# The last stretch with M = Wk Wq^T, k' = x M and raw x in place of q, and the first layer's transposes and weight semaphores

## The edit

q k^T = (xn Wq + bq)(xn Wk + bk)^T is computed as k' xn^T + e, with k' = xn M + u, M = Wk Wq^T, u = Wq bk, and e a scalar for each key, xn Wk bq + bq.bk, added to the scores by a matmul over one row. M is computed once at the start of the stretch from transposed weights. A block has 17 slots: 8 for k', 1 for e, 8 for v. x^T of four blocks is kept, and serves as the queries. The scores of tile j stand at slot 12 + 4 (j mod 4) counted from the start of the tile's own block, and its product with v one slot later. In the first layer, the transposes of x of the next window stand one slot later, and each of the three QKV weights has a semaphore of its own.

```diff
     Wq = np.asarray(inputs["L0_attn_W_qkv"], np.float32)
+    wt = np.stack([Wq[:, 0:D].T, Wq[:, D:2 * D].T, Wq[:, 2 * D:]])
     p["W_qkv"] = np.ascontiguousarray(
-        Wq.reshape(8, 128, 3, D).transpose(2, 1, 0, 3).reshape(3, 128, 8 * D))
+        wt.reshape(3, 8, 128, D).transpose(0, 2, 1, 3).reshape(3, 128, 8 * D))
...
-P1H_AT = {7: 0, 8: 1, 10: 2, 11: 3, 15: 4, 16: 5, 18: 6, 19: 7}
+P1H_AT = {8: 0, 9: 1, 11: 2, 12: 3, 16: 4, 17: 5, 19: 6, 20: 7}
...
+NGB = 17
 PV_AT = {}
 S_AT = {}
-for _tc in range(NTC):
-    _tiles = [j for j in range(_tc * 4 - 2, _tc * 4 + 2) if j >= 0] + ([30, 31] if _tc == 7 else [])
-    for _i, _j in enumerate(_tiles):
-        S_AT[_tc * 24 + 17 + _i if _i < 4 else 176 + 4 * _i + 4] = _j
-        PV_AT[(_tc + 1) * 24 + 4 * _i] = _j
-NG = 9 * 24 + 12
+for _j in range(32):
+    S_AT[NGB * (_j // 4) + 12 + 4 * (_j % 4)] = _j
+    PV_AT[NGB * (_j // 4) + 13 + 4 * (_j % 4)] = _j
+NG = NGB * NTC + 20
...
-    xnT = [at(f"xnT{i}", [128, NKC, 512], BF16, R2 + 49152 + 8192 * i) for i in range(2)]
-    qT3 = at("qT3", [128, NKC, 768], BF16, R2 + 65536)
+    xnT = [at(f"xnT{i}", [128, NKC, 512], BF16, R2 + off)
+           for i, off in enumerate((49152, 57344, 0, 8192))]
+    one = at("one", [128, 384], BF16, R2 + 16384)
+    erow = at("erow", [128, 768], BF16, R2 + 17152)
+    Mt = at("Mt", [128, NKC, D], BF16, R2 + 65536)
     assert R2 + 77824 == o
-    kT3 = at("kT3", [128, NKC, 768], BF16, o)
-    v3 = [at(f"v3_{i}", [128, D], BF16, o + 12288 + 2048 * i) for i in range(8)]
+    kT3 = at("kT3", [128, NKC, 768], BF16, o + 4096)
+    v3 = [at(f"v3_{i}", [128, D], BF16, o + 16384 + 2048 * i) for i in range(6)]
+    bqk = at("bqk", [128, NKC, 2], BF16, 65600 + 3776)
+    bpr = at("bpr", [128, NKC], F32, 65600 + 3808)
+    bps = at("bps", [128, 1], F32, 65600 + 3840)
+    bpb = at("bpb", [128, 2], BF16, 65600 + 3872)
+    ub = at("ub", [128, NKC], F32, 65600 + 3904)
+    we = at("we", [128, NKC], BF16, 65600 + 3936)
+    eb = at("eb", [128, 1], F32, 65600 + 4000)
...
-    d_const, ini, d_l1, d_wqs, d_Wf = [
-        sem(n) for n in ("d_const", "ini", "d_l1", "d_wqs", "d_Wf")]
+    d_const, ini, d_l1, d_wqs = [
+        sem(n) for n in ("d_const", "ini", "d_l1", "d_wqs")]
+    d_Wf = [sem(f"d_Wf{i}") for i in range(3)]
...
+        sp.wait_ge(pe_m, 17)
+        for tc in range(2, 4):
+            sp.dma_start(out=xnT[tc][:], in_=dr["xnTd"][tc]).then_inc(d_xn3[tc], 16)
         for G in range(NG):
-            tc, g = divmod(G, 24)
-            if g == 4 and 1 <= tc < NTC - 1:
-                sp.wait_ge(pe_q3, tc * 24)
-                sp.dma_start(out=xnT[(tc + 1) % 2][:], in_=dr["xnTd"][tc + 1]
-                             ).then_inc(d_xn3[(tc + 1) % 2], 16)
+            tc, g = divmod(G, NGB)
+            if g == 9 and 1 <= tc and tc + 3 < NTC:
+                sp.wait_ge(pe_bs, 4 * tc)
+                sp.dma_start(out=xnT[(tc + 3) % 4][:], in_=dr["xnTd"][tc + 3]
+                             ).then_inc(d_xn3[(tc + 3) % 4], 16)
...
-            pl.dma_start(out=flat(t), in_=dr["wqkv"][0, r]).then_inc(d_Wf, 16)
+            pl.dma_start(out=flat(t), in_=dr["wqkv"][0, r]).then_inc(d_Wf[r], 16)
...
-            pe.wait_ge(d_Wf, 48)
+            pe.wait_ge(d_Wf[r], 16)
...
+        pe.wait_ge(d_W3[0], 64)
+        pe.wait_ge(d_W3[1], 64)
+        for q in range(16):
+            pe_m3(pe, q)
+        pe_b3(pe)
         for G in range(NG):
-            tc, g = divmod(G, 24)
+            tc, g = divmod(G, NGB)
             if tc < NTC:
                 pe_proj(pe, tc, g)
             if G in PV_AT:
@@ -863,26 +883,54 @@
             if G in S_AT:
                 pe_s3(pe, S_AT[G])
 
+    def pe_m3(pe, q):
+        kc, h = divmod(q, 2)
+        if q >= 6:
+            pe.wait_ge(v_m, q - 5)
+        for d in range(NKC):
+            mm = pe.matmul(out=PS[:, q % 6, :], lhsT=W3[:, 1, d, kc * 128:(kc + 1) * 128],
+                           rhs=W3[:, 0, d, h * 512:(h + 1) * 512],
+                           start=(d == 0), stop=(d == NKC - 1))
+        mm.then_inc(pe_m, 1)
+
+    def pe_b3(pe):
+        pe.wait_ge(v_b, 2)
+        for r in range(2):
+            for m in range(NKC):
+                for d in range(NKC):
+                    pe.matmul(out=PS[:, 6, 16 * r + 2 * m:16 * r + 2 * m + 2],
+                              lhsT=W3[:, r, d, m * 128:(m + 1) * 128], rhs=bqk[:, d, :],
+                              start=(d == 0), stop=(d == NKC - 1))
+        pe.matmul(out=PS[0:1, 6, 32:34], lhsT=bpb[:, 0:1], rhs=ones_m[:, 0:2],
+                  start=True, stop=True).then_inc(pe_m, 1)
+
     def pe_proj(pe, tc, g):
-        r, m = divmod(g, 8)
-        n = tc * 24 + g
-        if m == 0 and tc == 0:
-            pe.wait_ge(d_W3[r], 64)
+        n = tc * NGB + g
+        if g == 9 and tc == 0:
+            pe.wait_ge(d_W3[2], 64)
+        if g == 8 and tc == 0:
+            pe.wait_ge(v_set, 4)
         if g == 0:
-            pe.wait_ge(d_xn3[tc % 2], 16 * (tc // 2 + 1))
+            pe.wait_ge(d_xn3[tc % 4], 16 * (tc // 4 + 1))
+            if tc == 0:
+                pe.wait_ge(v_m, 16)
         if n >= 3:
-            tcp, gp = divmod(n - 3, 24)
-            if gp < 16:
-                pe.wait_ge(a_q3, tcp * 16 + gp + 1)
+            tcp, gp = divmod(n - 3, NGB)
+            if gp < 9:
+                pe.wait_ge(a_q3, tcp * 9 + gp + 1)
             else:
-                pe.wait_ge(v_v3, tcp * 8 + gp - 15)
+                pe.wait_ge(v_v3, tcp * 8 + gp - 8)
+        m = g - 9
         for kc in range(NKC):
-            if r < 2:
-                mm = pe.matmul(out=PS[:, n % 3, :], lhsT=W3[:, r, kc, m * 128:(m + 1) * 128],
-                               rhs=xnT[tc % 2][:, kc, :], start=(kc == 0), stop=(kc == NKC - 1))
+            if g < 8:
+                mm = pe.matmul(out=PS[:, n % 3, :], lhsT=Mt[:, kc, g * 128:(g + 1) * 128],
+                               rhs=xnT[tc % 4][:, kc, :], start=(kc == 0), stop=(kc == NKC - 1))
+            elif g == 8:
+                mm = pe.matmul(out=PS[0:1, n % 3, :], lhsT=we[:, kc:kc + 1],
+                               rhs=xnT[tc % 4][:, kc, :], start=(kc == 0), stop=(kc == NKC - 1))
             else:
                 mm = pe.matmul(out=PS[:, n % 3, :],
-                               lhsT=xnT[tc % 2][:, kc, (m // 2) * 128:(m // 2) * 128 + 128],
+                               lhsT=xnT[tc % 4][:, kc, (m // 2) * 128:(m // 2) * 128 + 128],
                                rhs=W3[:, 2, kc, (m % 2) * 512:(m % 2) * 512 + 512],
                                start=(kc == 0), stop=(kc == NKC - 1))
         mm.then_inc(pe_q3, 1)
@@ -890,19 +938,26 @@
     def pe_s3(pe, jj):
         nb3 = min(3, 32 - jj)
         b0 = jj % 6
-        first = min(nb3, 6 - b0)
-        pe.wait_ge(a_q3, 16 * (min(jj + 2, 31) // 4 + 1))
+        first = min(nb3, 4 - jj % 4)
+        bq = (jj + nb3 - 1) // 4
+        pe.wait_ge(a_q3, 9 * (jj // 4) + 9)
+        pe.wait_ge(d_xn3[bq % 4], 16 * (bq // 4 + 1))
         if jj:
             pe.wait_ge(v_sT, jj)
         if t_before(jj):
             pe.wait_ge(a_si, t_before(jj))
-        for c0, c1, q0 in ((0, first, b0), (first, nb3, 0)):
-            if c0 < c1:
+        for a, e in ((0, first), (first, nb3)):
+            if a < e:
+                xq = xnT[((jj + a) // 4) % 4]
+                q0 = ((jj + a) % 4) * 128
                 for kc in range(NKC):
-                    mm = pe.matmul(out=PS[:, 7, c0 * 128:c1 * 128],
-                                   lhsT=kT3[:, kc, b0 * 128:b0 * 128 + 128],
-                                   rhs=qT3[:, kc, q0 * 128:(q0 + c1 - c0) * 128],
-                                   start=(kc == 0), stop=(kc == NKC - 1))
+                    pe.matmul(out=PS[:, 7, a * 128:e * 128],
+                              lhsT=kT3[:, kc, b0 * 128:b0 * 128 + 128],
+                              rhs=xq[:, kc, q0:q0 + (e - a) * 128],
+                              start=(kc == 0), stop=False)
+                mm = pe.matmul(out=PS[:, 7, a * 128:e * 128],
+                               lhsT=erow[0:1, b0 * 128:b0 * 128 + 128],
+                               rhs=one[0:1, 0:(e - a) * 128], start=False, stop=True)
         mm.then_inc(pe_bs, 1)
 
...
+        act.wait_ge(v_set, 4)
         for G in range(NG):
-            tc, g = divmod(G, 24)
-            if tc < NTC and g < 16:
+            tc, g = divmod(G, NGB)
+            if tc < NTC and g < 9:
                 act_q3(act, tc, g)
...
     def act_q3(act, tc, g):
-        n = tc * 24 + g
-        r, m = divmod(g, 8)
+        n = tc * NGB + g
         b0 = (tc * 4) % 6
-        dst = qT3 if r == 0 else kT3
         act.wait_ge(pe_q3, n + 1)
         if g == 0 and tc:
             act.wait_ge(pe_bs, tc * 4 - 2)
         first = min(4, 6 - b0)
-        for c0, c1, q0 in ((0, first, b0), (first, 4, 0)):
-            if c0 < c1:
-                ev = act.activation(out=dst[:, m, q0 * 128:(q0 + c1 - c0) * 128],
```

(49 more changed lines are left out.)

## The computation

```python
xn = layernorm(x)
# band attention, the last stretch of the kernel
q, k, v = split(xn @ W_qkv + b_qkv, 3)          # 1024 columns each
scores = q @ k.T / sqrt(1024 * 256)
scores *= tril(ones) * (1 - tril(ones, -256))    # band of 256, no softmax
s = layernorm(scores @ v, ln_w, ln_b)
# two layers of local attention (8 heads, windows of 512) and gated FFN, the rest of the kernel
g = silu(ffn(xn, wqkv, wo, w1, w2, ...))
out = x + s * g
```

## The kernel as it stood

| what | value |
|---|---|
| median of 3 runs | 3388.38 us (3384.0 to 3568.58) |
| profiled execution: its own time | 3381.59 us |
| its span (slowest core, core 3) | 3379.9 us |
| spans of the 8 cores | 3366.6 to 3379.9 us |
| mean granted clock | 0.974 to 0.977 |
| PE, DVE, ACT, POOL busy | 92%, 46%, 45%, 18% |

### Profiler output for the unedited kernel

How to read it: one execution, slowest core, us unless ns; L and a number is a source line. 1 busy time by engine, 2 the same in 40 slices (tenths; PEclk the granted TensorE clock), 3 DMA queues, 4 the chain that set the end, 5 groups by cost and what they waited for, 6 DMA issues and landing times.

```text
span 3379.9 us, 47797 instructions; the slowest of 8 cores (3366.6 to 3379.9 us)
## 1 busy us (share of the span) xinstructions
PE 3110.6 (92%) x15626; PEld 1389.4 (41%) x15626; DVE 1543.0 (46%) x2335; ACT 1522.3 (45%) x2163; POOL 592.2 (18%) x649
## 2 busy tenths in 40 slices
PE   3598899999989999999999999999999999999996
PEld 1143334444433444344444444444444444444443
DVE  4443445454545444354444444444444442145656
ACT  3444354453535454434353535353535352164655
POOL 3130303121221304030303030303030300000000
PEclk8699999999999999999999999999999999999997
DMA  5689664737374746544333333333333337222223
GB/s 124 131 185 207 182 165 146 183 124 190 123 174 147 179 157 143 150 128 143 115 135 115 135 116 134 117 133 117 133 118 132 118 101 238 98 73 94 100 78 104
DMA packets 116350, 463.57 MB, mean 137 GB/s; under 512 B 12464, under 2 KB 20784, under 8 KB 108592
## 3 DMA queue, kind: packets, MB, share of 16 engines
q1 hardware_dynamic: 99744, 392.94, 34.9%
q0 software_dynamic: 12336, 52.90, 10.6%
q10 hardware_dynamic: 4032, 14.68, 1.2%
HBM read 470.43 MB, written 72.35 MB: 161 GB/s over the span
## 4 chain that ended last, share of the span: by engine, by line
PE 70%; DVE 9%; ACT 8%; issue 8%; DMA 5%; POOL 0%; DVEq 0%; ACTq 0%; POOLq 0%; SPq 0%
PE ps L670 31%; PE ps L695 9%; PE ps L881 7%; PE ps L778 6%; PE ps L758 4%; PE ps L791 4%; PE ps L884 3%; DVE efd L1320 2%; PE ps L739 2%; DVE o_asm L1301 2%; ACT pT L1030 2%; DMA w2sl<-w 1%; DMA w1sl<-w1s 1%; ACT rl L1041 1%; ACT rl L1040 1%
## 5 line engine op out<-in xcount | busy, mean ns | idle before, releaser
L670 PE MATMUL ps<-h2n,w1sl 128*128 128x512 bf16 x5504 | 1260.1, 383 | 31.3 <-ACT h2n L1070 21.3
L670 PEld LDWEIGHTS ps<-h2n,w1sl 128*128 128x128 bf16 x5504 | 534.6, 99 | 657.6 <-issue 61.6
L778 PE MATMUL ps<-ffn,w2sl 128*128 128x512 bf16 x2816 | 669.9, 381 | 14.0 <-DMA w2sl<-w 12.6
L1226 DVE SCALAR_TENSOR_TENSOR ffn<-ps,c_cols,gel 128x512 bf16<-128x512 f32 x336 | 252.1, 750 | 707.4 <-PE ps L670 547.3
L1012 ACT ACTIVATE gel<-ps,c_cols 128x512 bf16<-128x512 f32 x336 | 230.6, 686 | 443.0 <-PE ps L670 440.7
L778 PEld LDWEIGHTS ps<-ffn,w2sl 128*128 128x128 bf16 x2816 | 261.9, 98 | 332.3 <-issue 61.2
L1030 ACT ACTIVATE pT<-ps,negm 128x1024 bf16<-128x1024 f32 (+3 forms) x312 | 325.6, 1078 | 91.6 <-PE ps L739 91.4
L645 POOL TENSOR_TENSOR efp<-yh,rs 128x512 f32<-128x512 bf16 x48 | 75.9, 1580 | 1459.0 <-DVE nb L1417 1459.0
L586 POOL TENSOR_TENSOR t<-qc,tab 128x512 f32<-128x512 bf16 x128 | 162.6, 1271 | 600.0 <-ACT qc L943 376.4
L881 PE MATMUL ps<-xnT,W 128*128 128x512 bf16 x1024 | 230.8, 379 | 1.2 <-DVE yh L1309 1.2
L1291 DVE TENSOR_TENSOR pT<-pT,c_mask_pf 128x512 bf16<-128x512 bf16 (+1 forms) x312 | 113.5, 364 | 248.7 <-ACT pT L1030 247.6
(11 more groups left out here) (137 smaller groups left out, 3121.3 us busy)
## 6 DMA issues: line engine op xcount, KB each, us to landing
w1sl<-w1s SPq DMA_DIRECT2D x330, 512.0 KB, 3.9
w2sl<-w2s SPq DMA_DIRECT2D x120, 704.0 KB, 4.4
W<-wqks SPq DMA_DIRECT2D x45, 1024.0 KB, 8.7
x<-x SPq DMA_DIRECT2D x32, 512.0 KB, 3.6
out<-x SPq DMA_DIRECT2D x32, 512.0 KB, 2.6
xr<-x ACTq DMA_DIRECT2D x28, 512.0 KB, 5.0
w1sl<-w POOLq DMA_DIRECT2D x22, 512.0 KB, 10.2
w1s<-w1sl SPq DMA_DIRECT2D x22, 512.0 KB, 9.3
```

The source lines that it names most:

```text
L670: mm = pe.matmul(out=PS[:, 2 * (k % 2) + ga, :], lhsT=w1sl[K % 4][:, kc, ga * 128:(ga + 1) * 128], rhs=h2n[:, kc, :], start=(j == 0), stop ...
L778: mm = pe.matmul(out=PS[:, c % 2, :], lhsT=w2sl[C % 2][:, fk, :], rhs=ffn[:, fk, :], start=(fk == 0), stop=(fk == PAIRS - 1))
L1226: dve.scalar_tensor_tensor(out=ffn[:, k, :], in0=PS[:, 2 * (k % 2) + 1, :], scalar=b1_c(s // NW, 1, k), in1=gel[k % 2][:], op0=ALU.add, op ...
```

## Timing with the edit

Change in run time: +0.49%.

| what | before | after |
|---|---|---|
| median of the runs compared | 3386 us | 3404.7 us |
| ratio, with its 95% interval | | 1.0049 (1.0026 to 1.0072) |
| profiled execution: its own time, its span | 3381.6, 3379.9 us | 3404.8, 3403.2 us |
| first matmul of the last stretch, mean of 8 cores | 2902.7 us | 2873.9 us |
| from there to the end, mean of 8 cores | 469.9 us | 520.1 us |

The kernel became half a per cent slower. Behind that stand two movements that nearly cancel: everything ahead of the last stretch is 29 us shorter, and the last stretch is 50 us longer.

What follows compares the result with a forecast made beforehand. TensorE was taken to bound the last stretch. Gains of 97, 8, 20 and 3 us less costs of 28, 10, 6 and 45 gave 39 us; with 5 left for VectorE, about 3354 us, range 3326 to 3382 us.

Steps and rivals of the forecast that it cites:

- the term of the Silu waits: Last stretch, scores in slots 3 and 7: TensorE waits about 3.2 us, two a block over seven blocks, 45 us lost.
- the tail: After the last projection: 49.4 us for six tiles, bound by VectorE's normalisation; three left at 6.7 us each, 20 us saved.
- The sum without Silu waits: Last stretch: the forecast's gains and costs taken together, leaving out the 45 us for scores waiting on the Silu.
- The one-row matmul behind each score: Last stretch: the added row term costs about 0.2 us a score by its columns, 6 us in all.
- The biases: Last stretch: 128 two-column matmuls, each with a weight load of 98 ns, at most 12.6 us, taken as 10.
- The head: Opening: a semaphore for each weight and later transposes give 0 to 6 us, taken as 3 us saved.
- The weights' semaphores: Opening: TensorE waits 5.7 us for the third weight; one semaphore each, with later transposes, should give 3 us.
- The strongest way to the other side: Last stretch: VectorE's mask late in every tile, 32 waits of 3 us and lower clock, 3460 us; slower given 0.03.
- the 5 that were left for VectorE: Last stretch: 5 us held back from the gain because VectorE has 11 instead of 13.6 us for a tile.

## Looking back

### Why the forecast of 3354 us was wrong, where 3405 was measured

The main cause of the measured outcome is the place of the Silu in ScalarE's order. In the last stretch a score may not start before the Silu of the tile before has read the PSUM bank that both use. With the new slots TensorE waited for it 24 times, 72.2 us in all, and its clock fell to 1.2 GHz behind the longer waits of each block. With the Silu moved ahead of the slot's eviction and nothing else changed, the waits fell to 5.5 us, a block of 512 tokens from 59.15 to 44.65 us, the stretch from 520.1 to 413.1, and the kernel from 3405 to 3293 us. The loss was partly hidden by a gain elsewhere: the later transposes of x, alone on the old kernel, took it from 3386 to 3355 us. That the time stayed within 2% of before, as forecast, is luck: the stretch missed its forecast by 81 us and the part ahead of it by 26 us the other way.

- **The step that failed: the term of the Silu waits, two a block at 3.2 us, 45 us in all. The Silu's order cost 107 us (520.1 - 413.1).** The mechanism was foreseen, and so were the fourteen waits that the term counted, for the scores in slots 3 and 7 of a block: they measured 46.7 us of idle time. Two things were not in the term, the waits elsewhere and the clock.
- **The waits elsewhere.** The score in slot 16 was passed over, because no eviction by ScalarE stands in the way there. But the Silu also stands behind the Square of its own tile, and the Square waits for VectorE's sum, which came late behind evictions of v: eight more waits of 1.7 to 2.4 us, 16.7 us. Two waits in the tail, behind the last projection, were 8.9 us. With the Silu moved for slots 3 and 7 alone the kernel took 3320 us, and with the third moved too 3293.
- **The clock: a wait was priced by its idle time alone.** The forecast's sum kept every matmul at full clock. From the start of the score in slot 3 to the end of the group behind it, TensorE took 6.52 us (3199.85 to 3206.37) where it takes 3.63 with the early Silu (3096.36 to 3099.99): 2.9 us more, nearly as much as the wait itself. In a block of 59.6 us the idle times are 2.09 + 3.27 + 3.27 = 8.6 us, and the other 5.9 of the 14.5 us between the two orders' mean blocks are nearly all clock. Of the 107 us, 67 are idle time (72.2 - 5.5) and 40 are not; by the granted clock in windows of 1 us, busy time times the missing share is 48 us (core 6) against 6 with the early Silu (core 0), which accounts for them. The Trainium skill, "TensorE: Matmul & The Clock Gate", in Part 1, "What's actually happening", says that "the default state is throttled, and activity releases the throttle"; the windows of this trace agree, 0.50 behind each of the fourteen waits of 3.27 us or more between projections, and 1.00 again after 3.4 to 6.8 us.
- **The rest of the stretch was dearer than forecast too.** The sum without Silu waits gives 394 us for the stretch; with the early Silu it took 413.1. A block was 42.3 us by the forecast's terms and 44.65 measured. The one-row matmul behind each score is most of that: it was taken at 0.2 us by its columns, 0.8 us a block, and cost 1.9. Before, a score of 384 queries took 1.30 us; with the row it takes 1.66, and where its queries lie in two blocks of x^T it is two pieces with a row each, 1.89 us. A wait of 0.95 us for the masked score in each block is the other part.
- **The biases were too dear.** 10 us were taken for 128 two-column matmuls, from a weight load's duration of 98 ns; they took 3.2 us. The loads overlap, so a duration was no price for a stream of them. What the forecast did not have is that the clock fell behind them too: the 1 us windows from 2912 to 2916 us show 0.82, 0.50, 0.50 and 0.50, about 1.7 us more for the first groups of k'.
- **The tail shrank less.** From the end of the last projection to the end of the kernel it was 49.4 us before, 29 forecast, 43.4 measured (core 6). The tail was taken as work of VectorE alone, at 6.7 us a tile. But the same chain of sum, Square, table load and Silu stands between one tile's product and the next tile's score, and there is no projection left to cover it. With the early Silu it was 36 us.
- **The head was worth nearly ten times the 3 us given to it.** The trace showed 18.0 us of waits for the normalised x in the first 260 us, and the forecast looked no further: over the whole first layer they are 44.2 us in 14 waits, and the shift of one slot left 10.7 in 2. The last stretch starts 29 us earlier. The weights' semaphores, which the forecast took from the wait of 5.7 us, left nothing that could be seen.
- **The strongest way to the other side was not the one that came.** VectorE's mask ahead of the product was feared, with 3460 us. TensorE waited 8.0 us for it in all.

In sum, by the means of the cores: the forecast's terms give 439 us for the stretch, and 520.1 were measured, 81 more. The Silu's order is 62 of them (107 against 45). The other 19 are 19 for the blocks and 7 for the tail with the early Silu, less 5 for the biases and the 5 that were left for VectorE; 3 us are open. Against the 81 stand 26 us in the head. That is 55 us where the gap is 51, which is taken on the slowest core.

### What to carry to other kernels

When slots are packed closer, follow each shared buffer through every engine in program order: what matters is not how long the reader takes but what its engine does ahead of it, waits included. Price waits of TensorE of 2 to 3 us in a dense stretch at more than their length (here 14.5 us a block for 8.6 us of idle time), since the matmuls behind them may run at 1.2 GHz. And add up a wait over all the steps in which it recurs before calling a small edit small: one slot more between a producer and its reader made the last stretch start 26 us earlier here.

### What the runs showed of the hardware that was not expected

- All fourteen idle times of TensorE of 3.27 to 3.43 us between projections were followed by matmuls at a granted clock of 0.50, for 3.4 to 6.8 us. Of the eight of 1.7 to 2.4 us three were, each of them 2.09 us long, and five were not, one of them 2.44 us long: the length of the wait alone does not tell. A waiting engine so cost itself 0 to 3 us more, about 40 us in the stretch.
- The clock also fell without a wait of that kind. TensorE's busy share was 1.00 while it ran the 128 matmuls of two columns (3.2 us), and the clock went to 0.50 for about 3.4 us right behind them, in the changed kernel and in the one with the early Silu.
- 128 matmuls of two columns, each with weights of its own, took 3.2 us, 25 ns each, while the profile gives each load 96 ns and each matmul 163 ns. The Trainium skill, "TensorE: Matmul & The Clock Gate", in "Wait — 56ns, not 53.3ns?", states that start-to-start never drops below about 25 ns however small N is; this trace agrees, with a 128x128 weight load for each.
- A table load of ScalarE took 1.28 us and the Silu started 0.01 us behind it (3197.39 + 1.28, 3198.68). The Trainium skill, "ScalarE: Activation LUTs", in "What ACT_TABLE_LOAD costs", adds a drain of about 1.38 us to the load. The trace does not show one, and here the measurement decides: from the end of the eviction (3196.68 + 0.69) to the start of the Silu it is 1.3 us.
